# Two heads in one mixture matmul's columns, another order inside a period of attention, and earlier row loads in sides

**Trace summary.** The page is one execution under the profiler, slowest core; times in us unless marked ns, Lnnn a source line. Parts: engine busy times, 40 slices in busy tenths (PEclk is TensorE's granted clock), DMA queues, the critical chain, the costliest instruction groups (busy, mean ns, idle before and its releaser), DMA issues.

```text
span 730.9 us, 23129 instructions
## 1 busy us (share of the span) xinstructions
PE 620.6 (85%) x8333; PEld 474.1 (65%) x8333; DVE 477.5 (65%) x1285; ACT 390.7 (53%) x900; POOL 322.7 (44%) x525
## 2 busy tenths in 40 slices
PE   2888299999978899989799999999849999999970
PEld 1555167777655455445566777767639899999970
DVE  2576567777752576675766888888754765555535
ACT  3787167767655144434366666676644444444430
POOL 3665221111120244453133256666565887555550
PEclk9999689999999899999799999999989999999995
DMA  8357836556592024578622544410022222222219
GB/s 216 99 161 192 191 70 139 142 142 154 139 212 55 41 97 188 186 227 286 264 51 50 101 112 110 103 41 28 25 64 60 70 78 75 63 64 59 64 35 343
DMA packets 65407, 87.66 MB, mean 120 GB/s; under 512 B 11529, under 2 KB 52753, under 8 KB 65297
## 3 DMA queue, kind: packets, MB, share of 16 engines
q1 hardware_dynamic: 55736, 74.84, 37.3%
q0 software_dynamic: 4352, 8.99, 3.5%
q10 hardware_dynamic: 5208, 2.36, 1.1%
HBM read 43.99 MB, written 41.96 MB: 118 GB/s over the span
## 4 chain that ended last, share of the span: by engine, by line
PE 52%; DVE 24%; issue 6%; ACT 4%; DMA 1%; POOL 1%; DVEq 0%; ACTq 0%; POOLq 0%; SPq 0%
PE bank L1780 12%; DVE nm L1039 10%; PE bank L1788 6%; PE bank L1634 5%; PE bank L794 5%; PE bank L750 4%; PE bank L805 4%; PE bank L816 2%; PE bank L776 2%; PE bank L779 2%; PE bank L733 2%; PE bank L812 2%; ACT pr L910 2%; DVE e0ch L1603 1%; PE bank L1768 1%
## 5 line engine op out<-in xcount | busy, mean ns | idle before, releaser
L910 ACT ACTIVATE pr<-bank 128x512 f32<-128x512 f32 x256 | 147.0, 604 | 75.7 <-PE bank L779 75.4
L1039 DVE TENSOR_REDUCE nm<-bank 128x8 f32<-128x1024 f32 x128 | 155.8, 1222 | 38.6 <-PE bank L750 37.8
L1780 PE MATMUL bank<-exxt,qq 128*128 128x128 f32 (+1 forms) x864 | 110.1, 278 | 1.1 <-ACT exxt L1821 0.7
L1780 PEld LDWEIGHTS bank<-exxt,qq 128*128 128x128 f32 (+1 forms) x864 | 101.6, 185 | 2.3 <-ACT exxt L1821 1.1
L1753 POOL DMA_INDIRECT results<-exy,exre x72 | 72.2, 1003 | 24.8 <-issue 24.6
L794 PE MATMUL bank<-pr,values 128*9 128x128 f32 x2048 | 81.8, 278 | 1.2 <-issue 1.2
L1634 PE MATMUL bank<-e0ch,expert_w 128*128 128x512 f32 x128 | 71.8, 644 | 7.1 <-DVE e0ch L1603 7.1
L776 PE MATMUL bank<-qq,kk 48*128 48x128 bf16 x1024 | 75.4, 221 | 1.7 <-ACT pr L910 1.5
L779 PE MATMUL bank<-mt,pick 64*128 64x128 bf16 x1024 | 75.5, 221 | 0.0
L1859 DVE TENSOR_TENSOR exhi<-bank,exsi 128x384 f32<-128x384 f32 x72 | 40.1, 558 | 49.0 <-PE bank L1780 43.0
L750 PE MATMUL bank<-kk,qq 48*128 48x128 bf16 x1024 | 53.2, 226 | 20.8 <-PEq L174 11.9
(11 more groups left out here) (243 smaller groups left out, 1158.8 us busy)
## 6 DMA issues: line engine op xcount, KB each, us to landing
sorted_in<-values SPq DMA_DIRECT2D x25, 715.0 KB, 6.4
kk<-k_parts SPq DMA_DIRECT2D x64, 96.0 KB
qq<-q_parts SPq DMA_DIRECT2D x64, 96.0 KB
exx<-sorted_in SPq DMA_DIRECT2D x72, 65.0 KB
kk<-k_parts SPq DMA_DIRECT2D x64, 64.0 KB
qq<-q_parts SPq DMA_DIRECT2D x64, 64.0 KB
k_parts<-pj_parts SPq DMA_DIRECT2D x8, 384.0 KB, 2.5
q_parts<-pj_parts SPq DMA_DIRECT2D x8, 384.0 KB, 3.1
```

Source lines behind the costliest of these rows:

```text
L910: act.activation(probs[c], st_bank[(n * NC + c) % ST][:], ACT.Exp, scale=scale).then_inc(exp_s, 1)
L1039: dve.tensor_reduce(neg_max[n % 2][:, u * 2 * C4:(u + 1) * 2 * C4], score_banks(n, u).rearrange("q (h k) -> q h k", k=T), AX_X, ALU.max, n ...
L1780: mm = pe.matmul(to[q.p][0:fn, f * T:(f + 1) * T], own_w[q.p][:, w0 + f0:w0 + f0 + fn], x, start=True, stop=True)
```

**Timings so far.**

- time, median of 3 runs: 730.45 us (727.8 to 732.94)
- profiled execution: time, span: 733.03 us, 730.9 us
- mean granted TensorE clock: 0.952
- busy: PE, PEld, DVE, ACT, POOL: 620.6, 474.1, 477.5, 390.7, 322.7 us
- chain that ended last: PE, DVE, issue, ACT: 52%, 24%, 6%, 4%
- SyncE's first issue of the stores of key groups 3 and 4: 47.33 us, 54.43 us
- end of VectorE's last rest in the projection (73.61 + 0.74): 74.35 us
- starts of two reductions one period apart, cross attention: 180.20 us, 184.37 us
- ScalarE copy of the output, 128x512: 64 times, 600 ns each
- VectorE reciprocal, product: 64 times each, 249 and 291 ns
- GpSimd addition of 128x512 in attention: 8 times, 1271 ns each

**Computes.**

```python
def attend(query_rows, ctx, wq, bq, wk, bk, wv, bv, wo, bo):  # B=32, T=128, D=128, H=16, Dh=8
    q, k, v = query_rows @ wq + bq, ctx @ wk + bk, ctx @ wv + bv   # split into 16 heads
    score = einsum('bhqd,bhkd->bhqk', q, k) / sqrt(Dh)            # layer 1: later keys masked
    out = einsum('bhqk,bhkd->bhqd', softmax(score, axis=-1), v)
    return out.transpose(0, 2, 1, 3).reshape(B, T, D) @ wo + bo

x = x + attend(layernorm(x), ctx, ...)     # layer 0, cross attention, no mask
x = x + top1_experts(layernorm(x))         # 8 experts of 128x128
x = x + attend(layernorm(x), ctx, ...)     # layer 1, causal mask
x = x + top2_experts(layernorm(x))         # 8 experts, hidden width 352
```

**Change tried.** The values are stored without their ones, and GpSimd copies each sequence's into a padded tile: for a pair of heads values and ones of the first, nine columns of zeros, values and ones of the second. The mixture's weights are eighteen columns of it, so two heads that stood beside each other in the output bank now lie beneath each other, accumulated by two matmuls into the same rows; the output has 256 columns in place of 512. The order of heads follows in the output weights. In a period VectorE normalises before the first reduction, the turned normalised output and its projection come earlier on TensorE, the maxima are turned last before the mixture, and `add` is done a period sooner. The loads of groups 0 and 1 that follow the projection's stores are issued one side (twelve pieces) at a time after groups 3 to 6, where both sides stood after groups 4 and 5.

```diff
--- before.py
+++ after.py
@@ -21,6 +21,7 @@
 VW = DH + 1
+WIDE_BUFS = 3
@@ -240,7 +241,8 @@
         kk = [sb(f"kk{p}", [128, H2, GT], BF16, attn) for p in range(QK_BUFS)]
-        values = [sb(f"values{l}", [128, B, H, VW], to=attn) for l in range(2)]
+        values = [sb(f"values{l}", [128, B, D], to=attn) for l in range(2)]
+        wide_values = [sb(f"wide_values{p}", [128, H2, 3, VW], to=attn) for p in range(WIDE_BUFS)]
         early_in = [[nc.alloc_semaphore(name=f"early_in{l}{g}") for g in range(QK_BUFS)] for l in range(2)]
@@ -258,11 +260,14 @@
+        def load_early_side(eng, l, g, side):
+            eng.wait_ge(stored[side][g % 2], STORED * (g // 2 + 1))
+            load_side(eng, l, g, side, early_in[l][g])
+
         def load_early(eng, l, g):
...
             for side in "kq":
-                eng.wait_ge(stored[side][g % 2], STORED * (g // 2 + 1))
-                load_side(eng, l, g, side, early_in[l][g])
+                load_early_side(eng, l, g, side)
@@ -333,7 +338,7 @@
                 by_column = lambda name: a[name].partition_broadcast(128)
-                FIRST_IN, REST_IN = 16 * 10, 16 * 8
+                FIRST_IN, REST_IN = 16 * 10, 16 * 15
@@ -381,7 +386,11 @@
                     later_on(qk_raw[0][:], a["L1_xattn_Wq"])
-                    later_on(wo[1][:], a["L1_xattn_Wo"])
+                    for k in range(2):
+                        from_rows = a["L1_xattn_Wo"][k * HALF:(k + 1) * HALF].rearrange("(u r) n -> u (r n)", u=2)
+                        for j in range(C4):
+                            row = k * HALF + j * 2 * DH
+                            later_on(wo[1][row:row + 2 * DH, :], from_rows[:, j * DH * D:(j + 1) * DH * D])
                     later_on(bq[1][:], by_row("L1_xattn_bq"))
@@ -389,8 +398,9 @@
                         store(Group(n // 2, n % 2))
-                        if n in (C_BUFS, C_BUFS + 1):
-                            load_early(sp, 0, n - C_BUFS)
+                        k = n - C_BUFS + 1
+                        if 0 <= k < 4:
+                            load_early_side(sp, 0, k // 2, "kq"[k % 2])
@@ -445,7 +455,8 @@
                             pe.wait_ge(rest_in, REST_IN)
-                            turn_weights((w_raw[3][:], D), *((e_raw[:, e, :], D) for e in range(3)))
+                            pe.wait_ge(w_ordered, 1)
+                            turn_weights((w_raw[4][:], D), *((e_raw[:, e, :], D) for e in range(3)))
                         if n == 2:
@@ -525,10 +536,8 @@
                             dve.tensor_tensor(
-                                values[l][:, g.n * G:(g.n + 1) * G, :, 0:DH],
-                                v_bank[l][:].rearrange("t (b h d) -> t b h d", b=G, d=DH),
-                                bv[l][:].unsqueeze(1).broadcast_to([128, G, D]).rearrange("t b (h d) -> t b h d", d=DH),
-                                ALU.add).then_inc(v_sum, 1)
+                                values[l][:, g.n * G:(g.n + 1) * G, :], v_bank[l][:].rearrange("t (b d) -> t b d", b=G),
+                                bv[l][:].unsqueeze(1).broadcast_to([128, G, D]), ALU.add).then_inc(v_sum, 1)
@@ -545,6 +554,14 @@
                         keep_values(g)
+                        if n == 0:
+                            dve.wait_ge(rest_in, REST_IN)
+                            for k in range(2):
+                                some = slice(k * HALF, (k + 1) * HALF)
+                                last = dve.tensor_copy(
+                                    w_raw[4][:, some].rearrange("p (j u d) -> p j u d", j=C4, u=2),
+                                    w_raw[3][:, some].rearrange("p (u j d) -> p j u d", u=2, j=C4))
+                            last.then_inc(w_ordered, 1)
                         if n == 1:
@@ -619,8 +636,9 @@
                             cut(g, i)
-                        if n < 2:
-                            pool.memset(values[n][:, :, :, DH:VW], 1.0)
+                        if n < WIDE_BUFS:
+                            pool.memset(wide_values[n][:, :, 0:3:2, DH:VW], 1.0)
+                            pool.memset(wide_values[n][:, :, 1, :], 0.0)
@@ -629,7 +647,7 @@
             probs = [probs_pair[c // 2][:, c % 2 * C4 * T:(c % 2 + 1) * C4 * T] for c in range(NC)]
-            o_t = [sb(f"ot{p}", [128, C4 * T], to=own) for p in range(2)]
+            o_t = [sb(f"ot{p}", [128, 2 * T], to=own) for p in range(2)]
             rec = [sb(f"rc{p}", [128, H], to=own) for p in range(2)]
@@ -755,7 +774,7 @@
                     pe.wait_ge(mt_s, n)
-                    pe.wait_ge(y_s, earlier(n - 3))
+                    pe.wait_ge(y_s, earlier(n - 2))
                     pe.transpose(max_bank, max_parts[n % 2][:].rearrange("q a r -> q (a r)"), ident4[:, 0, :]).then_inc(mt_ps, 1)
@@ -786,28 +805,28 @@
                         pe.wait_ge(ot_s, n)
+                        pe.wait_ge(wide_s, n + 1)
                     if causal and c < 2:
...
                     for j in range(C4):
-                        mm = pe.matmul(o_bank[32 * j:32 * j + VW, c * T:(c + 1) * T],
-                                       values[l][:, n, c % 2 * H2 + c // 2 * C4 + j, :], probs[c][:, j * T:(j + 1) * T],
-                                       start=True, stop=True)
+                        mm = pe.matmul(o_bank[32 * j:32 * j + 2 * VW, c % 2 * T:(c % 2 + 1) * T],
+                                       wide_values[n % WIDE_BUFS][:, c % 2 * C4 + j, c // 2:c // 2 + 2, :].rearrange("k s w -> k (s w)"),
+                                       probs[c][:, j * T:(j + 1) * T], start=c == 0, stop=c // 2 == 1, skip_group_check=True)
                     mm.then_inc(pv_s, 1)
...
                     pe.wait_ge(norm_s, n)
-                    for c in range(NC):
-                        to = c % 2 * PAIRS + c // 2
-                        mm = pe.transpose(ot_bank[:, to * T:(to + 1) * T], o_t[n % 2][:, c * T:(c + 1) * T], ident[:])
+                    for a in range(2):
+                        mm = pe.transpose(ot_bank[:, a * T:(a + 1) * T], o_t[n % 2][:, a * T:(a + 1) * T], ident[:])
                     mm.then_inc(ot_ps, 1)
...
                     pe.wait_ge(norm_s, n + 1)
-                    pe.wait_ge(mt_s, min(n + 4, B))
+                    pe.wait_ge(mt_s, min(n + 3, B))
                     pe.wait_ge(y_s, n)
@@ -861,8 +880,8 @@
                         scores_t(n, 0)
-                    if seq(n + 1):
-                        turn_maxima(n + 1)
+                    if seq(n - 2):
+                        turn_normalised(n - 2)
                     for bt in BATCHES if causal else ():
@@ -872,14 +891,16 @@
                         mix(n - 1, 3)
+                    if seq(n - 2):
+                        project_out(n - 2)
                     if seq(n + AHEAD):
...
                         scores_t(n, 1)
-                    if seq(n - 2):
-                        turn_normalised(n - 2)
                     if seq(n - 1):
                         turn_output(n - 1)
+                    if seq(n + 1):
+                        turn_maxima(n + 1)
                     for bt in BATCHES if causal else ():
@@ -888,8 +909,6 @@
                         follower.spread(pe, FIRST, 1)
-                    if seq(n - 2):
-                        project_out(n - 2)
                     if seq(n):
@@ -912,7 +931,7 @@
                     act.wait_ge(ot_ps, earlier(n - 1))
-                    act.copy(o_t[n % 2][:], o_bank[:]).then_inc(ot_s, 1)
+                    act.copy(o_t[n % 2][:], o_bank[:, 0:2 * T]).then_inc(ot_s, 1)
@@ -961,8 +980,8 @@
                         high(n + 2)
-                    if seq(n + 1):
-                        keep_maxima(n + 1)
+                    if seq(n - 2):
+                        keep_normalised(n - 2)
                     for bt in BATCHES if causal else ():
@@ -985,14 +1004,15 @@
                         keep_output(n - 1)
-                    if seq(n - 2):
-                        keep_normalised(n - 2)
                     for bt in BATCHES if causal else ():
...
                         exponential(n, 2)
+                    if seq(n + 1):
+                        keep_maxima(n + 1)
+                    if seq(n):
                         exponential(n, 3)
@@ -1042,14 +1062,15 @@
-                    view = ot_bank.rearrange("q (h w) -> q h w", w=32)
+                    view = ot_bank[:, 0:2 * T].rearrange("q (h w) -> q h w", w=32)[:, :, 0:2 * VW].rearrange(
+                        "q h (u d) -> q h u d", u=2)
+                    dens = rec[n % 2][:].rearrange("q (h u) -> q h u", u=2).unsqueeze(3)
                     dve.wait_ge(ot_ps, n + 1)
-                    dve.reciprocal(rec[n % 2][:].unsqueeze(2), view[:, :, DH:VW]).then_inc(rec_s, 1)
+                    dve.reciprocal(dens, view[:, :, :, DH:VW]).then_inc(rec_s, 1)
                     dve.wait_ge(rec_s, n + 1)
                     dve.wait_ge(on_ps, earlier(n - 1))
```

(43 more changed lines are left out.)

**Forecast.** SyncE's queue was taken to end the projection, TensorE nearly alone to bound cross attention, alternating engines causal attention. Savings of 5 + 10 + 8 = 23 us, 3 kept back, gave 710 us, between 701 and 723.

**Outcome.** Run time went down by 1.1%.

The changed kernel takes 723.5 us (median of 4 runs, 720.9 to 725.2), the kernel before 730.0 in the same comparison: ratio 0.989, interval 0.986 to 0.992. The forecast was 710 us, with 701 to 723 as its range.

What follows compares the result with a forecast made beforehand.

Steps and rivals of the forecast that it cites:

- I count the two transposes, 0.25 us in each of 32 periods: 8 us: Causal attention: two of four output transposes on TensorE saved, 0.25 us in each of 32 periods, 8 us.
- the batches and their links: Causal attention: it has hidden scores and batches besides, and VectorE's and ScalarE's links alternate with TensorE's; no size given.
- The strongest way to a slower kernel: Causal stage: normalising, widening and wider weights cost 0.5 us net in 64 periods, about 740 us; slower by over 1%: 0.05.
- Projection, 5 us: Projection stage before attention: loads by sides let the last store go out near 79 us, about 5 us saved.
- Cross attention, 0.32 us a period, 10 us in all: Cross attention: period falls from 4.17 to 3.85 us, 0.32 less, about 10 us in 32 sequences.
- The halves: Cross attention period's two halves: 2.05 us for the first, 1.8 for the second, 3.85 in all.
- may wait for ScalarE's copy: Cross attention: the projection, moved to the first half, may wait for ScalarE's copy; no size given to the wait.
- 3 us kept back for starts and batches: Whole kernel: 3 us of the 23 us summed saving held back for starts and batches.

**Why the prediction was wrong, and where it held.**

The main cause of the short gain: in causal attention the new order makes VectorE wait for the projection of the same period, at `add` (the projection's sum onto the rows), before it may do its routing steps. With nothing but `add` moved behind the steps that stand between the two reductions, the kernel takes 711.0 us instead of 723.5 (0.972 of the kernel before, from 0.989), and causal attention 166.3 us instead of 178.3. That is 1 us from the 710 forecast, but in other parts than forecast.

- *"I count the two transposes, 0.25 us in each of 32 periods: 8 us"* in causal attention. This is the step that failed. The stage went from 171.5 to 178.3 us, 6.8 up instead of 8 down. The prediction named the batches and their links, and then summed the stage as if TensorE bounded it and the order did not matter. But there VectorE has nine and eight small routing steps in two periods of every four, and the order decides whether they fall into its waits. Before, `add` took up a projection of the period before and waited 0.04 us at most. Now the projection stands in the same period, `add` waited 10.6 us for it in 20 periods, and the routing steps and the second reduction stood behind. With all of causal attention's order put back on TensorE, ScalarE and VectorE, the stage took 171.6 us: the whole rise is the order's. Even there the transposes, less what width and widening cost, gave only 1.0 us in 20 periods, 0.05 in each. With `add` moved in the new order the stage is 5.2 us below the kernel before, of the 8 counted.
- Another part of that loss is TensorE waiting in order for VectorE's normalising, which stands behind the routing steps. With the normalising alone moved ahead of them the kernel took 719.1 us, causal attention 172.9: about 4.4 us of the time, 3.1 us of them in the last period, where TensorE had waited 3.6 us at once. It does not add to the main cause: with `add` and the normalising both moved, causal attention took 166.8 us and the kernel 707.7.
- The TensorE clock is inside both. In the changed kernel it dropped from 2.4 to 1.2 GHz for 3.4 us around 439, 463 and 487 us, each after a wait of 0.88 us. Such a period took 7.1 us instead of 5.7 and the next one 5.4 instead of 5.75, so I estimate 3 us for the three. With `add` moved the clock did not fall there.
- Contention is seen, but its share in the loss is not shown. The first routing step took 0.92 us where it fell under GpSimd's mask of 1.09 us, and 0.18 in the kernel before, each the mean of five. It has two inputs in SBUF. The Trainium skill, "SBUF — State Buffer", section "Who interferes with whom", says that a DVE instruction with two SBUF inputs contends with a GpSimd instruction that reads SBUF, and that the shared port pair is an exclusive lock. The trace agrees: the step began inside the mask and ended 0.05 us behind it. With `add` moved this step was back at 0.18 us, but the mask then fell on a product that took 1.09 us instead of 0.33. So the gain of that run is not simply a hit that went away.
- *The strongest way to a slower kernel*, normalising before the reduction, widening before the mask and wider weights lengthening the causal chain. TensorE never waited for the widening of 0.30 us, and with the old causal order it and the width stay and the stage is 171.6 us. VectorE's normalising put first alone, the other engines in the old order, took 714.0 against 713.8 us, its stage 2.3 us more. So the worry was in the right stage and partly in the right instruction; `add`, which cost more, it did not name.
- *Projection, 5 us.* Right: the first scores start 4.8 us sooner, and the loads by sides alone took 725.3 us against 731.1.
- *Cross attention, 0.32 us a period, 10 us in all.* Right in sum, and partly by luck: 10.2 us for the stage, but 0.26 a period, which makes 8. The last seven periods gave 4.7 of the 10.2. With the old order they took 35.3 us in the kernel before, but 34.1 with only the loads changed and 30.6 with all but the two orders changed, and no run says why; the changed kernel took 30.6. The halves were estimated at 2.05 and 1.8 us and took 2.13 and 1.78. The two transposes, counted at 0.25 us, are worth 0.22 in the new order (4.13 us a period with four of them, 3.91 with two) and nothing in the old one (4.17 and 4.18). There the projection waited for ScalarE's copy, and the transposes filled that wait. The prediction's remark that the projection "may wait for ScalarE's copy" was meant for the new order. There a mixture stands between, and only 0.03 us of the chain is left of the wait, though the projection takes 0.49 us where it took 0.34.
- *3 us kept back for starts and batches.* The stage between the attentions, which the sum left out, was 3.7 us shorter; its cause is open. What follows causal attention was 4.3 us longer. In the 40 us from the first exponential of the last causal sequence the mean granted clock was 0.75, against 0.87 before. That is (0.87 - 0.75) x 40.4, or about 5 us of full-speed work, and agrees with the loss. Two of the experiments are the same from causal attention on: the old causal order, with two and with four transposes in cross attention. With clocks of 0.79 and 0.87 in that stretch they took 202.5 and 200.4 us for the rest. So this loss goes with the clock; no run isolated what sets it.

**What to carry to other kernels.**

When an operation moves one period earlier, ask on each engine what stands behind its new wait, in the fullest period and not in the plain one: on an engine that works in order, work that needs nothing belongs ahead of an operation that waits for its own period. A saved instruction counts only where its engine stays busy until the next dependency, so size a saving and the order that exposes it together, and per stage. Here the two transposes were worth 0.22 us a period in one order and nothing in the other.

**What the runs showed of the hardware.**

- A VectorE operation of 128x32 on two SBUF inputs took 0.92 us while GpSimd's affine select of 1.09 us ran, and 0.18 when it began ahead of it. The two steps behind it, one with an input in PSUM and one with a single input, took 0.19 us wholly under the select in the kernel before, as elsewhere. The product of 128x64 in the routing, with two SBUF inputs, took 0.89 us in the kernel before, in the changed one 0.50 us in two batches and 0.22 in three, and 1.09 us with `add` moved: a change of order moves such hits about.
- With the same two waits of 0.70 and 0.88 us, TensorE's clock stayed at 2.4 GHz in the periods of sequences 10 and 14 (5.73 us) and fell in those of 18, 22 and 26 (7.1 us). What tells them apart is not settled.
- 18 weight columns in place of 9 cost the mixture's matmuls next to nothing: 285 ns each, from 278.
